# Gates spread over partitions by DMA for steps 1 to 6 in place of 1 to 4, in loads of one pair of experts with a semaphore each

## The edit

The number of steps whose gates are spread by DMA goes from 4 to 6, so spread_product and spread_copy are left for steps 7 and 8 alone, and gates_copy and save_gates are now also done for steps 5 and 6. A spread is issued as three pairs of DMAs, each for one pair of experts with a semaphore of its own, and gate_hidden waits for its own pair. The pair's DMA moves a third of the bytes of the earlier one; the sum is the same. Around it the order of calls on every engine and the PSUM banks of almost all products are set anew (those tables, and the orders of the token part, are cut out here; they hold the same calls).

```diff
-DMA_SPREADS = 4
+DMA_SPREADS = 6
...
 SP_B = (
-    (0, 7, 6, 3, 5, 2),
-    (0, 4, 5, 3, 5, 7),
-    (3, 5, 1, 0, 6, 2),
-    (2, 4, 1, 7, 5, 6),
+    (4, 5, 2, 1, 6, 0),
+    (7, 2, 3, 4, 7, 5),
 )
...
-        gate_loaded = [sem(f"gate_loaded{k}") for k in range(2)]
+        gate_loaded = [[sem(f"gate_loaded{k}_{ep}") for ep in range(E // 2)] for k in range(2)]
...
                 sp.wait_ge(gatesc_set, f)
                 if f > 2:
-                    sp.wait_ge(gate_loaded[f % 2], 16 * GATE_LOADS * ((f - 1) // 2))
+                    for ep in range(E // 2):
+                        sp.wait_ge(gate_loaded[f % 2][ep], 16 * GATE_LOADS * ((f - 1) // 2))
                 for img in range(2):
                     sp.dma_start(gates_d[f % 2][E * img:E * img + E, 0:n],
                                  gates_c[f % 2][64 * img:64 * img + E, 0:n]).then_inc(gate_saved[f % 2], 16)
 
-            def spread_gates(f):
-                nt, tw, n = size(f)
-                sp.wait_ge(gate_saved[f % 2], 32 * ((f + 1) // 2))
-                if f > 2:
+            def spread_gates(f, ep):
+                nt, tw, n = size(f)
+                if ep == 0:
+                    sp.wait_ge(gate_saved[f % 2], 32 * ((f + 1) // 2))
+                if f > 2 and ep == 0:
                     sp.wait_ge(gh_set, E * (f - 2))
-                if f == 2:
-
+                if f == 2 and ep == 0:
                     sp.wait_ge(setup_w2_low, 2)
                     sp.wait_ge(ew1_low_set, 1)
                 for top in range(2):
-                    rows = gates_d[f % 2][top:2 * E:2, 0:n]
-                    sp.dma_start(gate_sp[f % 2][half(top), :, 0:n],
-                                 rows.unsqueeze(0).to_broadcast([C, E, n])).then_inc(gate_loaded[f % 2], 16)
+                    rows = gates_d[f % 2][2 * ep + top:2 * E:E, 0:n]
+                    sp.dma_start(gate_sp[f % 2][half(top), ep:E:E // 2, 0:n],
+                                 rows.unsqueeze(0).to_broadcast([C, 2, n])).then_inc(gate_loaded[f % 2][ep], 16)
...
-            load_flat(8); load_tall(8); save_gates(1); spread_gates(1); save_gates(2); spread_gates(2); store_out(1)
-            save_gates(3); spread_gates(3); save_gates(4); spread_gates(4); store_out(2); store_out(4); store_out(3)
-            store_out(5); store_out(6); store_out(7); store_out(8)
+            load_tall(8); load_flat(8); save_gates(1); spread_gates(1, 0); spread_gates(1, 1); spread_gates(1, 2)
+            save_gates(2); spread_gates(2, 0); spread_gates(2, 1); spread_gates(2, 2); save_gates(3)
+            spread_gates(3, 0); spread_gates(3, 1); spread_gates(3, 2); store_out(1); save_gates(4); store_out(2)
+            spread_gates(4, 0); spread_gates(4, 1); spread_gates(4, 2); save_gates(5); store_out(3)
+            spread_gates(5, 0); spread_gates(5, 1); spread_gates(5, 2); save_gates(6); spread_gates(6, 0)
+            spread_gates(6, 1); spread_gates(6, 2); store_out(5); store_out(4); store_out(6); store_out(7)
+            store_out(8)
...
-            pe.wait_ge(gatesr_set, 4); pe.wait_ge(inv_set, 8); expert_h2(4, 0); expert_h2(4, 1)
-            pe.wait_ge(qs_set, 7); inv_channels(8); pe.wait_ge(f1_set, 23); out_proj(7)
-            pe.wait_ge(gh_set, 20); expert_h2(4, 2); channels_y(5); pe.wait_ge(gh_set, 21); expert_out(4, 0)
-            pe.wait_ge(gh_set, 22); router(5); pe.wait_ge(h2_set, 7); logits(5); expert_h1(5, 0)
-            pe.wait_ge(gate_step, 81); expert_h1(5, 1); pe.wait_ge(f1_set, 25); expert_h1(5, 2)
-            pe.wait_ge(gh_set, 24); expert_h2(5, 0); expert_out(4, 1); expert_out(4, 2); expert_bias(4)
-            pe.wait_ge(f1_set, 30); fill(3); channels_y(6); out_tokens(4); router(6); gates_channels(5); logits(6)
-            out_proj(8); pe.wait_ge(y_low_set, 6); spread_product(5, 0)
-            pe.wait_ge(gate_step, 101); spread_product(5, 1); pe.wait_ge(h2_set, 8); spread_product(5, 2)
-            pe.wait_ge(gsp_set, 2); expert_h2(5, 1); pe.wait_ge(gsp_set, 4); expert_h1(6, 0)
-            pe.wait_ge(gh_set, 25); pe.wait_ge(gsp_set, 5); expert_h1(6, 1); pe.wait_ge(gh_set, 27); expert_h1(6, 2)
-            pe.wait_ge(gsp_set, 6); expert_h2(5, 2); pe.wait_ge(gh_set, 28); expert_h2(6, 0)
-            pe.wait_ge(f1_set, 33); expert_out(5, 0); pe.wait_ge(f1_set, 34); channels_y(7); expert_out(5, 1)
-            pe.wait_ge(f1_set, 35); router(7); expert_out(5, 2); expert_bias(5)
-            pe.wait_ge(f1_set, 36); gates_channels(6); logits(7); pe.wait_ge(y_low_set, 7); out_tokens(5)
-            pe.wait_ge(gate_step, 121); spread_product(6, 0); spread_product(6, 1)
-            pe.wait_ge(outt_set, 5); expert_h2(6, 1); pe.wait_ge(gsp_set, 8); expert_h2(6, 2)
-            pe.wait_ge(gh_set, 31); pe.wait_ge(gsp_set, 9); spread_product(6, 2); expert_out(6, 0)
-            pe.wait_ge(gsp_set, 10); pe.wait_ge(gh_set, 33); expert_h1(7, 0); pe.wait_ge(gsp_set, 12); expert_h1(7, 1)
-            pe.wait_ge(gh_set, 35); expert_h1(7, 2); expert_out(6, 1); expert_out(6, 2)
-            pe.wait_ge(f1_set, 39); expert_h2(7, 0); channels_y(8); expert_bias(6)
-            pe.wait_ge(f1_set, 40); gates_channels(7); pe.wait_ge(f1_set, 41); router(8); out_tokens(6)
-            pe.wait_ge(y_high_set, 8); pe.wait_ge(y_low_set, 8); spread_product(7, 0); logits(8)
-            pe.wait_ge(f1_set, 42); spread_product(7, 1); pe.wait_ge(gate_step, 141); spread_product(7, 2)
-            pe.wait_ge(gsp_set, 14); expert_h2(7, 1); pe.wait_ge(gsp_set, 16); expert_h1(8, 0)
-            pe.wait_ge(gh_set, 37); pe.wait_ge(gsp_set, 17); expert_h1(8, 1)
-            pe.wait_ge(gh_set, 38); pe.wait_ge(gsp_set, 18); expert_h2(7, 2); pe.wait_ge(f1_set, 44); expert_out(7, 0)
-            pe.wait_ge(gh_set, 39); pe.wait_ge(f1_set, 45); expert_h1(8, 2); pe.wait_ge(gh_set, 40); expert_h2(8, 0)
-            expert_out(7, 1); expert_out(7, 2); expert_bias(7); pe.wait_ge(f1_set, 46); gates_channels(8)
-            spread_product(8, 0); pe.wait_ge(res_set, 7); spread_product(8, 1)
-            pe.wait_ge(f1_set, 48); spread_product(8, 2); pe.wait_ge(gsp_set, 20); expert_h2(8, 1)
-            pe.wait_ge(gh_set, 43); pe.wait_ge(gsp_set, 21); expert_h2(8, 2); expert_out(8, 0)
-            pe.wait_ge(gh_set, 45); out_tokens(7); expert_out(8, 1); expert_out(8, 2); expert_bias(8); fill(13)
-            out_tokens(8); fill(18); fill(21)
...
+            pe.wait_ge(qs_set, 7); out_proj(7); pe.wait_ge(f1_set, 24); den_tokens(8); expert_h2(4, 1)
+            pe.wait_ge(inv_set, 8); expert_h2(4, 2); channels_y(5); expert_out(4, 0)
+            pe.wait_ge(gh_set, 22); router(5); pe.wait_ge(gh_set, 23); logits(5); inv_channels(8); expert_out(4, 1)
+            pe.wait_ge(gate_step, 81); expert_h1(5, 0); pe.wait_ge(qs_set, 8); expert_h1(5, 1); expert_out(4, 2)
+            expert_bias(4); expert_h2(5, 0); out_tokens(4); pe.wait_ge(f1_set, 28); expert_h1(5, 2); channels_y(6)
+            out_proj(8); gates_channels(5); pe.wait_ge(outt_set, 4); router(6); pe.wait_ge(gatesr_set, 5); logits(6)
+            expert_h1(6, 0); pe.wait_ge(f1_set, 30); pe.wait_ge(gate_step, 101); expert_h2(5, 1)
+            pe.wait_ge(h2_set, 8); expert_h2(5, 2); pe.wait_ge(f1_set, 31); fill(2)
+            pe.wait_ge(f1_set, 32); expert_h1(6, 1); pe.wait_ge(gh_set, 25); pe.wait_ge(f1_set, 33); expert_h2(6, 0)
+            pe.wait_ge(f1_set, 34); gates_channels(6); pe.wait_ge(gh_set, 26); fill(4)
+            pe.wait_ge(gh_set, 27); expert_h1(6, 2); pe.wait_ge(gh_set, 28); expert_out(5, 0)
+            pe.wait_ge(f1_set, 35); channels_y(7); expert_out(5, 1); pe.wait_ge(gh_set, 29); router(7)
+            expert_out(5, 2); expert_bias(5); pe.wait_ge(y_high_set, 7); pe.wait_ge(y_low_set, 7); logits(7)
+            out_tokens(5); pe.wait_ge(gate_step, 121); expert_h1(7, 0); pe.wait_ge(f1_set, 36); expert_h1(7, 1)
+            pe.wait_ge(outt_set, 5); expert_h2(6, 1); pe.wait_ge(gh_set, 32); expert_h1(7, 2)
+            pe.wait_ge(f1_set, 38); expert_h2(6, 2); pe.wait_ge(gh_set, 33); expert_out(6, 0)
+            pe.wait_ge(gh_set, 34); pe.wait_ge(f1_set, 39); expert_h2(7, 0); expert_out(6, 1); expert_out(6, 2)
+            pe.wait_ge(f1_set, 41); channels_y(8); gates_channels(7); expert_bias(6); router(8); spread_product(7, 0)
+            logits(8); pe.wait_ge(y_low_set, 8); spread_product(7, 1)
+            pe.wait_ge(gate_step, 141); spread_product(7, 2); pe.wait_ge(gsp_set, 2); expert_h2(7, 1)
+            pe.wait_ge(gh_set, 37); pe.wait_ge(gsp_set, 3); expert_h2(7, 2); pe.wait_ge(gsp_set, 5); expert_h1(8, 0)
+            pe.wait_ge(gh_set, 38); pe.wait_ge(gsp_set, 6); expert_h1(8, 1); pe.wait_ge(gh_set, 39); expert_out(7, 0)
+            expert_h2(8, 0); pe.wait_ge(gh_set, 40); pe.wait_ge(f1_set, 46); expert_h1(8, 2); expert_out(7, 1)
+            expert_out(7, 2); expert_bias(7); pe.wait_ge(f1_set, 48); gates_channels(8); out_tokens(6); fill(6)
+            spread_product(8, 0); spread_product(8, 1)
```

(122 more changed lines are left out.)

337 lines of the change are left out of this document (148 added, 189 removed), and 12 rows, old and new, of the table W2_B.

## What the kernel has to compute

```python
# x (16, 64, 56, 56) f32; per image 3136 tokens of 64 channels, and one cls token
t = unfold3x3(x)                                    # (b, 3136, 576)
h = (t * sigmoid(relu(t @ W1 + b1) @ W2 + b2)) @ W3 + b3
h = concat([cls_tok, h], axis=1)                    # 3137 tokens
# linear attention, 8 heads of 8 channels, rmsnorm before and after
a = layernorm(h)
a2 = a + linear_attention(rmsnorm(a, w_norm1), w_qkv, w_out, b_out)
h = h + (a2 + rmsnorm(a2, w_norm2))
# six experts, top 2 by a router
f = layernorm(h)
rh = relu(f @ router_w1 + router_b1)
p = softmax(rh @ router_w2 + router_b2)
top_w, top_i = top_k(p, 2); w = softmax(top_w)
h1 = relu(einsum(f, expert_w1) + expert_b1)         # (b, s, 6, 64)
h2 = relu(einsum(h1, expert_w2) + expert_b2)
eo = einsum(h2, expert_w3) + expert_b3
out = h + sum(take(eo, top_i) * w)
```

## The kernel as it stood

| | before |
|---|---|
| median of 3 runs | 227.5 us (227.18 to 230.72) |
| the profiled execution | 226.93 us, span 225.1 us |
| TensorE (PE) busy | 211.6 us (94%) |
| VectorE (DVE) busy | 165.6 us (74%) |
| ScalarE (ACT) busy | 152.5 us (68%) |
| GpSimd (POOL) busy | 101.9 us (45%) |
| granted TensorE clock | 0.99 to 1.0 on every core |
| read from HBM, written | 15.57 MB, 1.68 MB |

### One profiled run, no edit

One profiled execution on the slowest core, in us unless ns is written; L12 is line 12 of the kernel. 1 busy time (PEld: TensorE's weight loads), 2 busy tenths in 40 slices (PEclk: granted clock), 3 DMA queues, 4 the chain that ended last, 5 costly groups with the idle time before them and its releaser, 6 DMA issues.

```text
span 225.1 us, 5999 instructions; the slowest of 8 cores (222.1 to 225.1 us)
## 1 busy us (share of the span) xinstructions
PE 211.6 (94%) x2090; PEld 141.3 (63%) x2090; DVE 165.6 (74%) x458; ACT 152.5 (68%) x361; POOL 101.9 (45%) x85
## 2 busy tenths in 40 slices
PE   7999999999999999999986897999997899999995
PEld 5777776787777767787864474556454464555443
DVE  0365717466277657899988998698997999997963
ACT  3257549692999866887897595846472859678650
POOL 0103125227232248799858456702796937141000
PEclk9999999999999999999999999999999999999999
DMA  6980650060600600300006067056092011010102
GB/s 158 253 257 18 221 213 6 10 218 10 217 0 3 223 6 1 125 0 4 3 5 123 7 115 153 4 122 129 16 223 52 1 40 45 0 44 3 41 3 63
DMA packets 8690, 17.64 MB, mean 78 GB/s; under 512 B 804, under 2 KB 6484, under 8 KB 8660
## 3 DMA queue, kind: packets, MB, share of 16 engines
q1 hardware_dynamic: 8660, 17.26, 28.8%
HBM read 15.57 MB, written 1.68 MB: 77 GB/s over the span
## 4 chain that ended last, share of the span: by engine, by line
PE 67%; DMA 12%; DVE 9%; issue 6%; ACT 2%; SPq 1%; POOL 1%; DVEq 0%; ACTq 0%; POOLq 0%
PE ps L473 11%; PE ps L500 8%; PE ps L523 8%; DMA gate_sp<-gates_d 7%; PE ps L742 5%; PE ps L722 5%; PE ps L708 4%; PE ps L560 3%; PE ps L543 2%; DVE gh L1600 2%; DMA x_tile<-x_rows 2%; PE ps L732 2%; PE ps L508 2%; PE ps L652 2%; PE ps L585 2%
## 5 line engine op out<-in xcount | busy, mean ns | idle before, releaser
L1301 DVE SCALAR_TENSOR_TENSOR gated<-th,x_tile 128x448 f32<-128x448 f32 (+1 forms) x72 | 38.4, 566 | 11.2 <-ACT th L896 7.5
L896 ACT ACTIVATE th<-ps,b_half 128x448 f32<-128x448 f32 (+1 forms) x72 | 38.5, 599 | 7.4 <-PE ps L500 5.4
L1600 DVE SCALAR_TENSOR_TENSOR gh<-ps,eb_neg,gate_sp 128x448 f32<-128x448 f32 (+1 forms) x48 | 28.6, 619 | 5.6 <-DMA gate_sp<-gates_d 2.6
L1114 ACT ACTIVATE f<-ps,packed 128x448 f32<-128x448 f32 (+1 forms) x48 | 26.5, 589 | 7.5 <-PE ps L722 3.9
L473 PE MATMUL ps<-x_tile,packed 128*64 128x224 f32 (+1 forms) x256 | 25.3, 345 | 0.6 <-DMA packed<-pack 0.4
L523 PE MATMUL ps<-gated,packed 128*64 128x224 f32 (+1 forms) x256 | 24.2, 333 | 1.4 <-DVE gated L1301 1.2
L722 PE MATMUL ps<-f,packed 64*64 64x448 f32 (+1 forms) x192 | 20.2, 509 | 3.3 <-ACT th L896 1.5
L1194 POOL TENSOR_TENSOR h_low<-h,h_high 128x448 fp32r<-128x448 f32 (+1 forms) x8 | 8.4, 1046 | 32.9 <-ACT h_high L884 16.6
L473 PEld LDWEIGHTS ps<-x_tile,packed 128*64 128x64 f32 x256 | 17.4, 144 | 6.0 <-DMA packed<-pack 1.0
L742 PE MATMUL ps<-gh,packed 128*64 128x448 f32 (+1 forms) x96 | 20.1, 513 | 0.9 <-DVE gh L1600 0.8
L523 PEld LDWEIGHTS ps<-gated,packed 128*64 128x64 f32 x256 | 16.1, 136 | 7.7 <-DVE gated L1301 1.6
(11 more groups left out here) (172 smaller groups left out, 507.2 us busy)
## 6 DMA issues: line engine op xcount, KB each, us to landing
x_tile<-x_rows SPq DMA_DIRECT2D x6, 672.0 KB, 6.5
...
```

The lines of the kernel that those rows point to most:

```text
L896: act.activation(th[g % TH_SLOTS][:, 0:n], bank(W2_B[s - 1][u], n), ACT.Tanh, bias=b2_half[:, u // 2:u // 2 + 1], scale=0.5).then_inc(th_s ...
L1114: act.activation(f1[k % 4][:, 0:n], bank(H1_B[f - 1][j], n), ACT.Relu, bias=cst("eb1")[:, j // 2:j // 2 + 1]).then_inc(f1_set, 1)
L1301: dve.scalar_tensor_tensor(by_tile(gated[g % GATED_SLOTS][:, 0:n]), by_tile(th[g % TH_SLOTS][:, 0:n]), 1.0, x_view(s, u), ALU.add, ALU.mul ...
L1600: dve.scalar_tensor_tensor(gh[k % 4][:, 0:n], bank(H2_B[f - 1][j], n), eb2_neg[:, j:j + 1], gate_sp[f % 2][:, j % 2 * (E // 2) + j // 2, 0 ...
```

## On the chip

The edit cost 1.2% of the run time.

| | before | after |
|---|---|---|
| median | 227.65 us (227.18 to 230.72, 5 runs) | 230.82 us (229.68 to 254.41, 5 runs) |
| ratio after to before | | 1.0122, interval 1.0069 to 1.0175 |
| the profiled execution, its span | 226.93, 225.1 us | 229.82, 228.0 us |
| PE, DVE busy | 211.6, 165.6 us | 212.8, 167.6 us |
| ACT, POOL busy | 152.5, 101.9 us | 147.2, 102.6 us |

The account below looks back on a forecast made before the run. From 160 us on VectorE and TensorE were taken to bound the kernel in turns. TensorE's 2.4 us and VectorE's about 2 us, partly overlapping, were to take 3 to 3.5 us off 227.5: 224.2 us, range 221.5 to 227.2.

Parts of the forecast that it names:

- The first term: From 160 us on: twelve spread products removed, 2.4 us of TensorE, as four took 0.81 us on the chain.
- The second term: At gate_hidden's 2.6 us wait for gate_sp loads: the first pair lands earlier, freeing about 2 us of VectorE.
- The term put at nothing: Added loads for steps 5 and 6: no collision on DMA engines; about 6 us to first use, VectorE operations in between.
- The way to the other side: Loads of steps 5 and 6 take 10 us, VectorE stands still about 2 us before each; kernel ends at 229 us.
- The token part: Token part, with the drain of steps 7 and 8: work kept, new order may shift about a microsecond either way.

## Afterwards

### Why the prediction was wrong

The prediction was 224.2 us with a range to 227.2; measured were 230.82 us, 1.2% slower than the kernel before. The main cause is the new order of the calls, with its new table of PSUM banks, which the prediction took for free: it keeps VectorE and TensorE waiting for each other even when the gates are there. From the router logits of step 6 to those of step 7 the changed kernel takes 14.2 us instead of 11.5. With gates that are there from the start (steps 5 and 6 take those that steps 3 and 4 left in DRAM) it still takes 14.05 us, and the old order and banks with the same gates take 11.5. The whole kernels took 1.0087 (interval 1.0042 to 1.0133) and 0.9876 (0.9782 to 0.9969) of the time of the kernel before.

The wait for the gates is only about 0.2 of the 2.7 us. But the way over DRAM is what an order has to cover: on the slowest core it takes 8.6 us from the last gate of step 5 to its first use, where the product and copy took 3.5 us, and in the old order it leaves VectorE waiting for 6 us twice. The last output operation comes 2.4 us later (means of the cores): all other stretches together give back 0.4 us.

Point by point:

- **The first term, the removed products are worth 2.4 us of TensorE: wrong.** They were put on the sum because four of them stood on the chain with 0.81 us. Two kernels that differ in just these twelve products and twelve copies (and two copies of gates), both in the old order and with hardly a wait for gates, had nearly the same times in the two stretches behind the logits of step 6: 11.51 and 12.09 us with them, 11.50 and 11.97 without. VectorE, 9.5 to 9.6 of 10 us busy there, sets the pace, and time taken from TensorE and ScalarE turns into their idle time. The rows that the prediction itself quoted had VectorE at 9.60 and 9.54; a chain shows which engine happened to be last at a point, not which one bounds.
- **The second term, less waiting for the loads by pairs, about 2 us: right within the interval.** With only the pairs added to the kernel before, it took 0.9924 of its time (interval 0.9876 to 0.9972), 1.7 us less, and VectorE waited for none of these loads. In the trace 0.9 us of it lie between the logits of steps 4 and 5; another 0.9 us lie between those of steps 2 and 3, where two more cores had their full clock.
- **The term put at nothing, the added loads are hidden by the order and cost nothing: the step that failed most.** The way was put at about 6 us; it took 8.6: 1.6 us until the store starts, 1.39 of store, 0.64 to the start of the load, 4.87 of load. That it is mostly hidden is right: VectorE waited 0.9 us for gates in the whole kernel. But hiding a wait by moving work in front of it was taken for free. With the kernel before in its old order and the gates of steps 5 and 6 over DRAM, the time was 240.99 us, and the two stretches after the logits of step 6 took 19.7 and 19.1 us; with the same kernel and gates that are there from the start 11.5 and 12.0. So the bare wait, with the lower clock that comes behind it, is worth 15.4 us. The new order buys back most of that, at the price of 2.5 us in the stretch that remain even with gates that are there from the start (14.05 us, 11.5 in the old order). 0.4 of the 2.5 us come from two cores whose clock was lower; the other six took 13.7 us.
- **The way to the other side** named 229 us, from loads of 10 us that make VectorE stand still. That the time was near it is luck, as the mechanism was another: the loads by pairs took 4.8 to 4.9 us on the chain and VectorE hardly waited.
- **The token part "about a microsecond either way": right in sum.** The new order lost 0.8 us up to the logits of step 1, 0.8 and 1.1 us between the logits of steps 1 and 2 and of 5 and 6, and won 1.6 and 1.2 us between those of 3 and 4 and of 4 and 5 (some 0.9 us of the latter is what the pairs alone give).

How the new order loses it, as far as the trace shows: on the slowest core of the kernel before TensorE is busy 7.8 of the 8 us from 184 us on, on that of the changed kernel 5.3. It stands still 0.60 us for residual(8) (VectorE's sum behind the attention of step 8), 0.59 us for relu1 and then 1.17 us for the first gate_hidden of step 5, which VectorE has behind sixteen gate operations of step 6. By the code, none of the three is a wait for data. Each stands in front of a product whose PSUM bank the awaited operation still reads: bank 3 for expert_h2(5, 2), bank 7 for a filler product, bank 1 for expert_h2(6, 0). What TensorE could not do then comes in one piece after the gates of step 6, ahead of the logits of step 7: 6.6 us from the last gate to the logits, where it was 1.2 us.

This could not be pinned to one call. With the gates there from the start, moving the first four gate_hidden of step 5 forward made the stretch longer (16.9 us), moving TensorE's transposes of the gates of step 6 behind the expert products too did not help (17.7 us), and moving ScalarE's relu1 of step 6 ahead of the operations that wait for VectorE and GpSimd as well brought it to 13.6 us, just where it was with none of the three on a core with full clock (13.7). The 16.9 and 17.7 us contain a lower clock; the one core that kept 1.00 in the second of these kernels took 15.3 us. That the old order with its old banks has 11.5 us is shown; which calls or which banks make the remaining 2.1 us is open, and no run changed the banks alone.

The changed kernel depends on the loads by pairs: with two loads for all six experts, still for steps 1 to 6 and in the new order, it took 261.16 us.
